# Regrouping the second attention's loop, and the outer dimension of its stores, in a two-layer decoder on one core

## The chip, the core and the metric

The kernel runs on one core of a Trainium2 chip, as one program for five engines: TensorE (PE: matmuls and transposes, which write the accumulator memory PSUM), VectorE (DVE), ScalarE (ACT), GpSimd (POOL) and SyncE (SP, which issues most DMAs). The engines run independently and wait for each other on semaphores only. The metric is the device time of one execution in microseconds: 431.2 us, the median of three runs (430.79 to 432.49).

## The reference

Two decoder layers over x of shape (2, 512, 128): batches b = 0 and 1, 512 tokens each. Layer 0 has a linear attention over random features, a cross-attention and a quantised feed-forward net. Layer 1 has an attention, a pooled cross term and a mixture of eight experts. The change touches layer 1's attention, which the reference computes so (16 heads of 8 channels):

```
    scale = e ** (-0.5)
    idx = jnp.arange(s, dtype=jnp.float32)
    dist_w = jnp.abs(idx[None, :] - idx[:, None]) / s
    q = (x @ Wq.T).reshape(b, s, h, d)
    k = (x @ Wk.T).reshape(b, s, h, d)
    v = (x @ Wv.T).reshape(b, s, h, d)
    attn = jnp.einsum('bqhd,bkhd->bhqk', q, k) * scale
    attn = attn * dist_w
    attn = jax.nn.softmax(attn, axis=-1)
    out = jnp.einsum('bhqk,bkhd->bqhd', attn, v).reshape(b, s, e)
...
    out = (out - mu) * jax.lax.rsqrt(var + 1e-05) * ln_gamma + ln_beta
```

Its argument is the layer-normalised x, and its result is added to x.

## The kernel before

Up to about 139 us the first layer runs. Then q and k of layer 1 are projected (L596) with the channels permuted by `by_place` on the host, so that row 64*a + 8*d + h of the result holds channel d of one head: `h` counts the eight pairs of heads, and `a` is the head's place in its pair.

**Split and stored.** So that the scores can be computed in bf16 without losing fp32's digits, q and k are each split into three bf16 parts (L941, L1300, L946, L1303: copy, residue, copy, residue). For each batch, SP stores the six pieces of 128x512 bf16 to DRAM (`qk_parts`, L333), and the parts are read back in another layout (`load_run`, L289), in three runs of 1, 2 and 3 parts and for two row ranges each; GpSimd issues the loads for the first batch's keys, SP the others. `heads` then holds, for each pair of heads, 48 rows (six terms of eight channels) at rows 0 and 64. Each load waits for the stores it reads (`parts_stored`), and each queue does its work in order: SP issues the first batch's stores, then its loads of that batch, then the second batch's stores and loads, then the experts' weights.

Meanwhile VectorE computes a one-hot matrix for the pooled term (L1316 to L1327), in its own order ahead of the loop.

**The loop.** There are 16 pairs of heads (`NPAIR`: eight for each batch) and eight tiles (`NPSTEP`) in each: tile i is 128 queries (q = 0 to 3) of one of the pair's two heads (a = 0, 1) against all 512 keys. A tile goes through five steps, each with its semaphore:

1. `scores` (TensorE, L625): one matmul for each tile, two tiles in a call, into one of banks 0 to 3 (`scores_psum`). A bank is written again when VectorE has read it (`tw_ready`).
2. L1375 (VectorE): times the distance, into `tw` (ring, eight tiles), and the row maximum into `tmax` (`tw_ready`).
3. The shift, tile minus its row maximum, in place. GpSimd (L1045) does tiles 0, 3 and 6 of each pair, VectorE (L1381) the other five.
4. `turn` (TensorE, L635): four 128x128 transposes into bank 4 or 5 (`t_psum`). It waits for the shift and for the Exp that read the bank before (`p_ready`).
5. Exp (ScalarE, L965): from that bank to `pT` (`p_ready`).

After a pair's eight tiles `values` (L649) multiplies by v, in two pieces of eight products (16 instructions) each, into bank 6 or 7; ScalarE copies the sums (`oT1`, L800), `turn_out` (L659) transposes them back, and `divide` (VectorE, L1335 and L1336) divides by the sum of the weights. In the second batch VectorE also works on the first batch's layer norm (L1363, L1364, L1341) between tiles of four pairs. Behind the loop ScalarE takes the layer norm's square root (`lno_deviation`, L954), for which it must load a table, and VectorE finishes both batches.

The order on each engine is the order in which the program's loops issue; there is no scheduler.

Of the kernel before, what the change touches and what calls it, by code (L numbers as in the profile page):

```python
# [15 lines left out]
ALU = mybir.AluOpType  # L16
# [41 lines left out]
POOL_STEPS = (0, 3, 6)  # L58


def shifted_before(i, by_pool):

    return sum(((n % NPSTEP) in POOL_STEPS) == by_pool for n in range(i))

# [44 lines left out]
def build(nc, x_in, ctx_in, ctxkT_in, xmask_in, lens_in, wqkv0_in, wqk0_in, wo0_in, rf_in, bias0_in, clips_in,  # L109
          wgu_in, wd_in, wqkv1_in, gamma_in, beta_in, win_in, bin_in, gres_in, ginit_in,  # L110
          wg_in, w1_in, w3_in, w2_in, const_in, jbits_in, out, parts_dram):
    with ExitStack() as ctx:
# [10 lines left out]
        def cst(name, rows=P):  # L123
# [143 lines left out]
            "scores_psum tw_ready shifted_pool shifted_dve oT1_ready o_psum t_psum p_ready pv_done wdb_used out1_ready lno_var lno_std x3_ready "  # L267
# [11 lines left out]
        bank = [psum[:, i, :] for i in range(8)]  # L279

# [15 lines left out]
        def _(sp):  # L296
# [52 lines left out]
        def _(pe):  # L349
# [263 lines left out]
            def scores(i):  # L613

                if i >= 4:
                    pe.wait_ge(s["tw_ready"], i - 2)
                pair, q = i // NPSTEP, (i % NPSTEP) // 2
                b, hp = divmod(pair, HP)
                if i == b * NPSTEP * HP:
# [3 lines left out]
                for a in range(2):  # L623
                    rows = slice(64 * a, 64 * a + KS)
                    pe.matmul(bank[(i + a) % 4], lhsT=heads[rows, b, 0, hp, q * P:(q + 1) * P],  # L625
                              rhs=heads[rows, b, 1, hp, :], start=True, stop=True).then_inc(s["scores_psum"], 1)

            def turn(i):
                by_pool = i % NPSTEP in POOL_STEPS

                pe.wait_ge(s["shifted_pool"] if by_pool else s["shifted_dve"], shifted_before(i, by_pool) + 1)
                if i >= 2:
                    pe.wait_ge(s["p_ready"], i - 1)
                for k in range(4):
                    last = pe.transpose(bank[4 + i % 2][:, k * P:(k + 1) * P], tw[:, i % 8, k * P:(k + 1) * P], ident)  # L635
                last.then_inc(s["t_psum"], 1)

            def values(pair, part):

                b, hp = divmod(pair, HP)  # L640
                if part == 0:
                    pe.wait_ge(s["p_ready"], NPSTEP * (pair + 1))
                    if pair >= 2:
                        pe.wait_ge(s["out1_ready"], pair - 1)
                for k in (2 * part, 2 * part + 1):
                    for u in range(2):
                        for a in range(2):
                            at = 32 * (2 * u + a)
                            last = pe.matmul(bank[6 + pair % 2][at:at + 32, 0:2 * P], lhsT=vpad[:, b * TB + k, 2 * hp + a, :],  # L649
                                             rhs=pT[:, pair % 2, a, k, :].rearrange("p (c u n) -> p u c n", c=2, u=2)[:, u],  # L650
                                             start=(k == 0), stop=(k == 3), tile_position=(0, at))
                if part == 1:
                    last.then_inc(s["pv_done"], 1)

            def turn_out(pair):

                pe.wait_ge(s["oT1_ready"], pair + 1)
                for c in range(2):
                    last = pe.transpose(bank[6 + pair % 2][:, (2 + c) * P:(3 + c) * P], oT1[:, pair % 2, c * P:(c + 1) * P], ident)  # L659
# [3 lines left out]
            scores(2)  # L663
            for i in range(0, NPSTEP * NPAIR, 2):
                pair, q = i // NPSTEP, (i % NPSTEP) // 2
# [124 lines left out]
        def _(act):  # L790
# [166 lines left out]
            for i in range(NPSTEP * (NPAIR + 1) + 2):  # L957
                pair, j = divmod(i, NPSTEP)
                if i == NPSTEP * (NPAIR + 1):
                    lno_deviation(0)  # L960
                if pair < NPAIR:
                    act.wait_ge(s["t_psum"], i + 1)
                    if pair >= 2:
                        act.wait_ge(s["pv_done"], pair - 1)
                    act.activation(pT[:, pair % 2, i % 2, :, (j // 2) * P:(j // 2 + 1) * P],  # L965
                                   bank[4 + i % 2].rearrange("p (k n) -> p k n", k=4), ACT.Exp).then_inc(s["p_ready"], 1)
                if pair >= 2 and j == 1:
                    act.wait_ge(s["pv_done"], pair - 1)
                    copy(oT1[:, pair % 2, 0:2 * P], bank[6 + pair % 2][:, 0:2 * P]).then_inc(s["oT1_ready"], 1)
# [28 lines left out]
        def _(pool):  # L998
# [42 lines left out]
            for i in range(NPSTEP * NPAIR):  # L1041
                if i % NPSTEP not in POOL_STEPS:
# [13 lines left out]
        def _(dve):  # L1056
# [272 lines left out]
            def divide(pair):  # L1329
# [3 lines left out]
                o = bank[6 + pair % 2][:, 2 * P:4 * P].rearrange("p (t a d) -> p t a d", t=TB, a=2)  # L1333
# [21 lines left out]
            for i in range(NPSTEP * NPAIR + 1):  # L1355
                pair, j = divmod(i, NPSTEP)
                if 3 <= pair < NPAIR and j == 2:
                    divide(pair - 3)

                t = pair - HP - 2  # L1360
                if 0 <= t < TB and j == 3:
# [180 lines left out]
```

## Time and profile before

| | |
|---|---|
| median of three runs | 431.2 us |
| the profiled execution, its time | 433.18 us |
| its span in the trace | 431.4 us |
| mean granted TensorE clock | 0.869 of full speed |
| PE busy | 350.3 us, 81% of the span, 2333 instructions |
| DVE busy | 327.6 us, 76%, 915 |
| ACT busy | 187.2 us, 43%, 339 |
| POOL busy | 125.0 us, 29%, 85 |
| first score of the loop to its last Exp | 166.98 to 294.30 us |

The shares are means over stages that have different limits, so they say little alone: the loop takes 127 of the 431 us, and the stretch from 139 to 167 us is the preparation of its operands. A row of a trace view gives start, duration, engine, line and operation, and in brackets how long the engine stood idle before it and what released it. A matmul's record is longer than the step to the next one, because matmuls overlap in the pipeline: what a step costs is read from the starts.

### The profile page before, as it was taken

To read this page: it belongs to the slowest core of one execution; us is meant where nothing else is said; L and a number is where in the kernel's file an instruction comes from. 1 tells how busy PE (TensorE), PEld (TensorE's weight loads), DVE (VectorE), ACT (ScalarE), POOL (GpSimd) and SP (SyncE) were. 2 spreads that over 40 slices of the span, in tenths; PEclk is the share of its full clock that TensorE was granted. 3 is DMA by queue.
4 is the path that set the end of the run, shared out by engine and by line. 5 is a ranking of instruction groups with operands and counts; after the bars stand their busy time and mean duration, and the time that the engine had idled before them with its cause. 6 is when DMAs were issued, how large, how long until landed. Compare 5 with 4: busy or idle time off the path is not lost.

```text
span 431.4 us, 6685 instructions
## 1 busy us (share of the span) xinstructions
PE 350.3 (81%) x2333; PEld 214.1 (50%) x2333; DVE 327.6 (76%) x915; ACT 187.2 (43%) x339; POOL 125.0 (29%) x85
## 2 busy tenths in 40 slices
PE   8979877871526503999999999999758799999996
PEld 3433454650113301666666665665545354554996
DVE  4998874878688764999999999995962665655665
ACT  4687535651521601556555565564123243443000
POOL 5500003320000113666766667660023123100000
PEclk9999977996555855899999999999555899999999
DMA  8100000000000153494000000000000000000001
GB/s 245 61 2 2 0 2 1 2 2 0 0 0 1 53 102 96 112 258 115 2 1 2 2 3 2 2 1 2 0 2 0 1 1 2 0 2 0 2 2 49
DMA packets 10768, 12.12 MB, mean 28 GB/s; under 512 B 1412, under 2 KB 9583, under 8 KB 10351
## 3 DMA queue, kind: packets, MB, share of 16 engines
q1 hardware_dynamic: 10079, 10.68, 9.1%
q0 software_dynamic: 224, 0.79, 0.9%
q8 instruction: 19, 0.31, 0.3%
q10 hardware_dynamic: 432, 0.23, 0.2%
q14 instruction: 14, 0.11, 0.1%
HBM read 9.59 MB, written 2.10 MB: 27 GB/s over the span
## 4 chain that ended last, share of the span: by engine, by line
PE 61%; DVE 21%; DMA 5%; ACT 5%; issue 3%; POOL 3%; SPq 0%; DVEq 0%; POOLq 0%; ACTq 0%
PE psum L735 14%; PE psum L635 12%; PE psum L748 7%; PE psum L649 6%; PE psum L625 4%; DMA qk_parts<-arena 3%; POOL ring L1045 2%; PE psum L399 2%; PE psum L717 2%; PE psum L356 2%; PE psum L410 2%; PE psum L429 2%; DVE ring L1375 2%; PE psum L596 1%; DVE y L1084 1%
## 5 line engine op out<-in xcount | busy, mean ns | idle before, releaser
L965 ACT ACTIVATE big<-psum 128x512 f32<-128x512 f32 x128 | 70.3, 595 | 72.2 <-PE psum L635 71.6
L1045 POOL TENSOR_SCALAR ring<-ring,tmax 128x512 f32<-128x512 f32 x48 | 83.2, 1736 | 47.1 <-DVE tmax L1375 47.0
L1375 DVE CUSTOM_DVE_ANT_0 ring<-psum,const 128x512 f32<-128x512 f32 x128 | 86.2, 683 | 12.8 <-PE psum L625 12.8
L635 PE MATMUL psum<-const,ring 128*128 128x128 f32 x512 | 73.1, 285 | 1.9 <-POOL ring L1045 1.5
L635 PEld LDWEIGHTS psum<-const,ring 128*128 128x128 f32 x512 | 56.0, 143 | 20.1 <-issue 15.2
L735 PE MATMUL psum<-big,arena 128*128 128x512 f32 x128 | 62.0, 625 | 0.3 <-DVE big L1429 0.3
L1381 DVE TENSOR_SCALAR ring<-ring,tmax 128x512 f32<-128x512 f32 x80 | 40.1, 501 | 0.0
L625 PE MATMUL psum<-big 48*128 48x512 bf16 x128 | 25.9, 404 | 15.5 <-DMA big<-qk_parts 14.5
L994 ACT ACTIVATE sg<-psum 128x512 f32<-128x512 f32 x32 | 19.1, 597 | 42.7 <-PE psum L735 41.6
L735 PEld LDWEIGHTS psum<-big,arena 128*128 128x128 f32 x128 | 24.3, 202 | 23.6 <-issue 23.5
L1051 POOL TENSOR_TENSOR big<-y,sc 128x1024 f32<-128x1024 f32 x8 | 16.2, 2030 | 65.4 <-PE psum L717 36.6
L649 PE MATMUL psum<-big,vpad 128*32 128x256 f32 x512 | 34.1, 385 | 0.0
L800 ACT ACTIVATE big<-psum 128x512 f32<-128x512 f32 (+3 forms) x34 | 21.7, 642 | 24.8 <-PE psum L565 8.7
L1036 POOL TENSOR_TENSOR big<-big,nmx 128x616 f32<-128x616 f32 x8 | 9.7, 1216 | 62.1 <-DVE nmx L1233 62.1
L1429 DVE TENSOR_TENSOR big<-psum,sg 128x512 f32<-128x512 f32 x24 | 16.5, 690 | 12.5 <-ACT sg L994 12.3
L1438 DVE SCALAR_TENSOR_TENSOR x<-psum,smask,x 128x128 f32<-128x128 f32 x64 | 18.0, 344 | 10.4 <-PE psum L748 10.4
L625 PEld LDWEIGHTS psum<-big 48*128 48x128 bf16 x128 | 6.1, 93 | 34.3 <-issue 29.7
L289 POOL DMA_DIRECT2D big<-qk_parts x6 | 3.3, 552 | 65.9 <-DMA qk_parts<-arena 65.9
L748 PEld LDWEIGHTS psum<-w,big 128*128 128x128 f32 x192 | 21.6, 192 | 0.5 <-issue 0.5
L748 PE MATMUL psum<-w,big 128*128 128x128 f32 x192 | 21.6, 275 | 0.0
L649 PEld LDWEIGHTS psum<-big,vpad 128*32 128x32 f32 x512 | 13.4, 109 | 10.9 <-issue 4.5
L800 ACT ACTIVATE yT<-psum 128x512 f32<-128x512 f32 x12 | 7.1, 595 | 20.7 <-PE psum L356 17.1
(239 smaller groups left out, 546.7 us busy)
## 6 DMA issues: line engine op xcount, KB each, us to landing
arena<-in_w SPq DMA_DIRECT2D x2, 1024.0 KB, 11.4
qk_parts<-arena SPq DMA_DIRECT2D x12, 128.0 KB
big<-qk_parts SPq DMA_DIRECT2D x6, 192.0 KB
big<-qk_parts SPq DMA_DIRECT2D x6, 128.0 KB
x<-in_x SPq DMA_DIRECT2D x2, 256.0 KB, 3.5
out_x<-x SPq DMA_DIRECT2D x2, 256.0 KB, 2.3
const<-in_const SPq DMA_DIRECT2D x1, 486.5 KB
wqkv<-in_wqkv SPq DMA_DIRECT2D x2, 192.0 KB, 4.0
```

The lines of the kernel that those rows point to most:

```text
L625: pe.matmul(bank[(i + a) % 4], lhsT=heads[rows, b, 0, hp, q * P:(q + 1) * P], rhs=heads[rows, b, 1, hp, :], start=True, stop=True).then_in ...
L635: last = pe.transpose(bank[4 + i % 2][:, k * P:(k + 1) * P], tw[:, i % 8, k * P:(k + 1) * P], ident)
L649: last = pe.matmul(bank[6 + pair % 2][at:at + 32, 0:2 * P], lhsT=vpad[:, b * TB + k, 2 * hp + a, :], rhs=pT[:, pair % 2, a, k, :].rearrang ...
L735: last = pe.matmul(bank[2 + 2 * (g % 3) + w], lhsT=ww[:, e, c * P:(c + 1) * P], rhs=ysT[:, e % 2, b * S:(b + 1) * S], start=True, stop=True)
L748: last = pe.matmul(bank[2 * (e % 4) + b][:, (t % TB) * D:(t % TB + 1) * D], lhsT=hmoe[e][:, c, t * P:(t + 1) * P], rhs=w2[:, e, c, :], sta ...
L800: return act.activation(o, i, ACT.Copy)
L965: act.activation(pT[:, pair % 2, i % 2, :, (j // 2) * P:(j // 2 + 1) * P], bank[4 + i % 2].rearrange("p (k n) -> p k n", k=4), ACT.Exp).th ...
L994: act.activation(sg[:, u, :], bank[2 + 2 * (g % 3)], ACT.Silu).then_inc(s["silu_ready"], 1)
L1045: pool.tensor_scalar(tw[:, i % 8, :], tw[:, i % 8, :], tmax[:, i % 8:i % 8 + 1], None, ALU.subtract).then_inc(s["shifted_pool"], 1)
L1375: dve.tensor_tensor_reduce(out=tw[:, i % 8, :], in0=bank[i % 4], in1=cst("dist")[:, at:at + S], scale=1.0, scalar=-3.0e38, op0=ALU.mult, o ...
L1381: dve.tensor_scalar(tw[:, o, :], tw[:, o, :], tmax[:, o:o + 1], None, ALU.subtract).then_inc(s["shifted_dve"], 1)
L1438: ins = dve.scalar_tensor_tensor(x[:, t, :], bank[2 * (e % 4) + b][:, (t % TB) * D:(t % TB + 1) * D], smask[:, t, e:e + 1], x[:, t, :], AL ...
```

## The change

- The stores of the parts have 64 rows outside and the two places of a pair inside, where they had two outside and 64 inside. `by_place` permutes the channels accordingly (row 16*d + 2*h + a), so DRAM holds the same layout and the loads are unchanged.
- The loop works in groups of four tiles (`NG`). TensorE issues the scores of the next group's four tiles, then the four tiles' transposes, then either all the products of the pair before (`values`, one piece) or the transposes back.
- The transposes go round three banks, 4 to 6; the sums are in bank 7 (bank 0 for the last pair).
- Of a pair's eight shifts GpSimd does tiles 0, 4 and 6, ScalarE tiles 1 and 5, VectorE tiles 2, 3 and 7. ScalarE's gives maximum minus tile, and the Exp of such a tile has scale -1.
- VectorE does the four maxima of a group, then the group's shifts, then a division or the layer norm's pieces.

```diff
+SHIFT_BY = ("pool", "act", "dve", "dve", "pool", "act", "pool", "dve")
+NG = 4
...
-                        sp.dma_start(parts_dram[b, w, :, n if w == 0 else 2 - n].rearrange("a d h n -> a (d h) n"),
+                        sp.dma_start(parts_dram[b, w, :, n if w == 0 else 2 - n].rearrange("a d h n -> (d h) a n"),
                                      part[:, w, n, b * S:(b + 1) * S]).then_inc(parts_stored[b][n], 16)
...
+                for i in range(NG * n, NG * n + NG, 2):
+                    q = (i % NPSTEP) // 2
+                    if n:
+                        pe.wait_ge(s["tw_ready"], i - 2)
...
-                if i >= 2:
-                    pe.wait_ge(s["p_ready"], i - 1)
+                if i >= 3:
+                    pe.wait_ge(s["p_ready"], i - 2)
...
             scores(0)
-            scores(2)
-            for i in range(0, NPSTEP * NPAIR, 2):
-                pair, q = i // NPSTEP, (i % NPSTEP) // 2
-                if i + 4 < NPSTEP * NPAIR:
-                    scores(i + 4)
-                turn(i)
-                turn(i + 1)
-                if pair >= 1 and q in (1, 3):
-                    values(pair - 1, q // 2)
-                if pair >= 2 and q == 2:
-                    turn_out(pair - 2)
-            values(NPAIR - 1, 0)
-            turn_out(NPAIR - 2)
-            values(NPAIR - 1, 1)
+            for n in range(2 * NPAIR):
+                if n + 1 < 2 * NPAIR:
+                    scores(n + 1)
+                for i in range(NG * n, NG * n + NG):
+                    turn(i)
+                if n >= 2 and n % 2 == 0:
+                    values(n // 2 - 1)
+                if n >= 2 and n % 2 == 1:
+                    turn_out(n // 2 - 1)
+            values(NPAIR - 1)
             turn_out(NPAIR - 1)
...
+            def shift(i):
+                act.wait_ge(s["tw_ready"], i + 1)
+                act.activation(tw[:, i % 8, :], tw[:, i % 8, :], ACT.Identity, scale=-1.0,
+                               bias=tmax[:, i % 8:i % 8 + 1]).then_inc(s["shifted_act"], 1)
...
+            for n in range(2 * NPAIR + 1):
+                for m in range(NG):
+                    if n:
+                        exp_turned(NG * (n - 1) + m)
+                    if n < 2 * NPAIR and SHIFT_BY[(NG * n + m) % NPSTEP] == "act":
+                        shift(NG * n + m)
+                if n >= 3 and n % 2 == 1:
+                    copy_out((n - 3) // 2)
+            lno_deviation(0)
+            copy_out(NPAIR - 1)
...
+            for n in range(2 * NPAIR):
+                pair = n // 2
+                for i in range(NG * n, NG * n + NG):
+                    largest(i)
+                for i in range(NG * n, NG * n + NG):
+                    if SHIFT_BY[i % NPSTEP] == "dve":
...
+                if n % 2 == 0 and pair >= 2:
+                    divide(pair - 2)
...
-        return w.reshape(D, HP, 2, DH8).transpose(0, 2, 3, 1).reshape(D, D)
+        return w.reshape(D, HP, 2, DH8).transpose(0, 3, 1, 2).reshape(D, D)
```

TensorE in the loop, one pair in the middle, before (L625 scores, L635 transposes of tiles, L649 values, L659 transposes back):

```order
L649 MATMUL psum<-big,vpad 32x256 x8
L625 MATMUL psum<-big 128x512 x2
L635 MATMUL psum<-const,ring 128x128 x8
L659 MATMUL psum<-const,sg 128x128 x2
L625 MATMUL psum<-big 128x512 x2
L635 MATMUL psum<-const,ring 128x128 x8
L649 MATMUL psum<-big,vpad 32x256 x8
L625 MATMUL psum<-big 128x512 x2
L635 MATMUL psum<-const,ring 128x128 x8
L625 MATMUL psum<-big 128x512 x2
L635 MATMUL psum<-const,ring 128x128 x8
```

and now (L631 scores, L641 transposes, L656 values, L665 transposes back):

```order
L631 MATMUL psum<-big 128x512 x4
L641 MATMUL psum<-const,ring 128x128 x16
L656 MATMUL psum<-big,vpad 32x256 x16
L631 MATMUL psum<-big 128x512 x4
L641 MATMUL psum<-const,ring 128x128 x16
L665 MATMUL psum<-const,sg 128x128 x2
```

The same matmuls stand in six runs a pair instead of eleven.

ScalarE from its last copy ahead of the loop, before (L965 Exp, L800 copies):

```order
L800 ACTIVATE vpad<-psum 128x64x8 x2
L965 ACT_TABLE_LOAD
L965 ACTIVATE big<-psum 128x4x128 x18
L800 ACTIVATE sg<-psum 128x256
L965 ACTIVATE big<-psum 128x4x128 x8
```

and now (L961 its shift, L969 Exp, L802 copies):

```order
L802 ACTIVATE vpad<-psum 128x64x8 x2
L961 ACTIVATE ring<-ring,tmax 128x512
L969 ACT_TABLE_LOAD
L969 ACTIVATE big<-psum 128x4x128 x2
L961 ACTIVATE ring<-ring,tmax 128x512
L969 ACTIVATE big<-psum 128x4x128 x4
L961 ACTIVATE ring<-ring,tmax 128x512
L969 ACTIVATE big<-psum 128x4x128 x4
L961 ACTIVATE ring<-ring,tmax 128x512
L969 ACTIVATE big<-psum 128x4x128 x2
L802 ACTIVATE sg<-psum 128x256
```

Each shift stands behind two Exps of the group before, the copy of the sums behind a whole group of Exps, and the table load behind the first shift.

SP's queue from the first batch's stores on, before:

```order
L333 DMA qk_parts<-arena 2x64x512 x6
L289 DMA big<-qk_parts 8x4096 x2
L289 DMA big<-qk_parts 16x4096 x2
L289 DMA big<-qk_parts 24x4096 x2
L333 DMA qk_parts<-arena 2x64x512 x6
```

and now:

```order
L338 DMA qk_parts<-arena 64x2x512 x6
L294 DMA big<-qk_parts 8x4096 x2
L294 DMA big<-qk_parts 16x4096 x2
L294 DMA big<-qk_parts 24x4096 x2
L338 DMA qk_parts<-arena 64x2x512 x6
```

Only the stores' outer dimension differs, 64 for 2.

## Rows read from the trace of the kernel before

**Rows 1.** Windows: each engine's busy time in a stretch, granted clock, DMA share.

```profile
core 0: us, PE busy (x) PEld busy (x) DVE busy (x) ACT busy (x) POOL busy (x), PEclk, DMA share, GB/s
...
145.00:147.00 2.00, 0.41 (x4) 0.22 (x2) 1.83 (x5) 1.96 (x4) 0.00 (x0) 1.00 0.14 48
...
161.00:163.00 2.00, 0.00 (x0) 0.00 (x0) 0.00 (x0) 0.00 (x0) 0.85 (x2) 0.50 0.73 197
...
210.00:218.00 8.00, 7.98 (x79) 4.95 (x77) 7.67 (x26) 4.91 (x10) 5.50 (x4) 1.00 0.01 2
...
258.00:266.00 8.00, 7.86 (x74) 4.84 (x74) 7.93 (x28) 4.68 (x10) 5.18 (x3) 1.00 0.01 2
```

**Rows 2.** Timeline ahead of the loop: start, duration, what, idle before and releaser.

```profile
139.06 10.67 SPq L333 DMA_DIRECT2D qk_parts<-arena  x6
...
142.14 1.29 DVE L1303 TENSOR_TENSOR arena<-arena 128x512 bf16<-128x512 f32 x2 [0.68 <-ACT arena L800]
...
157.81 0.48 DVE L1327 TENSOR_SCALAR onehot<-tmp,const 77x512 f32<-77x512 f32 x1
...
166.98 1.04 PE L625 MATMUL psum<-big 48*128 48x512 bf16 x4 [14.55 <-DMA big<-qk_parts]
167.60 0.69 DVE L1375 CUSTOM_DVE_ANT_0 ring<-psum,const 128x512 f32<-128x512 f32 x1 [9.31 <-PE psum L625]
...
168.21 0.69 DVE L1375 CUSTOM_DVE_ANT_0 ring<-psum,const 128x512 f32<-128x512 f32 x1
...
168.97 0.61 PE L625 MATMUL psum<-big 48*128 48x512 bf16 x2 [0.95 <-DVE tmax L1375]
```

**Rows 3.** Timeline of TensorE in the loop, and its last values.

```profile
201.12 0.39 PE L625 MATMUL psum<-big 48*128 48x512 bf16 x2
...
205.25 1.09 PE L635 MATMUL psum<-const,ring 128*128 128x128 f32 x8
206.18 0.38 PE L659 MATMUL psum<-const,sg 128*128 128x128 f32 x2
206.49 0.39 PE L625 MATMUL psum<-big 48*128 48x512 bf16 x2
206.81 1.09 PE L635 MATMUL psum<-const,ring 128*128 128x128 f32 x8
207.84 1.07 PE L649 MATMUL psum<-big,vpad 128*32 128x256 f32 x16
208.84 0.39 PE L625 MATMUL psum<-big 48*128 48x512 bf16 x2
...
293.59 1.93 PE L649 MATMUL psum<-big,vpad 128*32 128x256 f32 x32
```

**Rows 4.** Chain that ended last, in the second batch: start, duration, what.

```profile
250.62 1.00 PE psum L649 x16
...
258.66 1.00 PE psum L649 x16
```

**Rows 5.** DMAs: issue durations (min/median/max ns), times to landing, the output's issue.

```profile
L333 SPq DMA_DIRECT2D qk_parts<-arena x12: 483/2020/4037, 139.1 to 171.6; - x12
...
DMA to landing us min/median/max: 4.0/5.4/7.0
...
out_x<-x SPq DMA_DIRECT2D x2, 256.0 KB, 2.3
```

**Rows 6.** Durations: two groups (busy us, mean ns), GpSimd's shift (min/median/max ns).

```profile
L1381 DVE TENSOR_SCALAR ring<-ring,tmax 128x512 f32<-128x512 f32 x80 | 40.1, 501 | 0.0
...
L873 ACT ACTIVATE big<-ring,const 128x512 f32<-128x512 f32 x16 | 11.3, 707 | 0.0
...
L1045 POOL TENSOR_SCALAR ring<-ring,tmax x48: 1568/1736/1900, 168.4 to 290.3; 128x512 f32<-128x512 f32 x48
```

**Rows 7.** Timeline of ScalarE at the loop's end.

```profile
293.21 1.09 ACT L965 ACTIVATE big<-psum 128x512 f32<-128x512 f32 x2 [0.32 <-PE psum L635]
...
295.13 1.28 ACT L954 ACT_TABLE_LOAD   x1
```

More of the change, by code:

```diff
@@ L57, with shifted_before @@
 NPSTEP = 8
-POOL_STEPS = (0, 3, 6)
-def shifted_before(i, by_pool):
-    return sum(((n % NPSTEP) in POOL_STEPS) == by_pool for n in range(i))
+SHIFT_BY = ("pool", "act", "dve", "dve", "pool", "act", "pool", "dve")
+NG = 4
+def shifted_before(i, by):
+    return sum(SHIFT_BY[n % NPSTEP] == by for n in range(i))
 SEL_J = 16
@@ L279, in build, with sums_bank @@
         bank = [psum[:, i, :] for i in range(8)]
+        def sums_bank(pair):
+            return bank[7 if pair < NPAIR - 1 else 0]
         def load_run(queue, b, w, run, done):
@@ L622, in scores @@
                         pe.wait_ge(heads0_by_pool, 2 * len(TERM_RUNS) * 16)
[L623 to L626, printed above, removed]
+                for i in range(NG * n, NG * n + NG, 2):
+                    q = (i % NPSTEP) // 2
+                    if n:
+                        pe.wait_ge(s["tw_ready"], i - 2)
+                    for a in range(2):
+                        rows = slice(64 * a, 64 * a + KS)
+                        pe.matmul(bank[i % 4 + a], lhsT=heads[rows, b, 0, hp, q * P:(q + 1) * P],
+                                  rhs=heads[rows, b, 1, hp, :], start=True, stop=True).then_inc(s["scores_psum"], 1)
@@ L634, in turn, with values @@
                 for k in range(4):
-                    last = pe.transpose(bank[4 + i % 2][:, k * P:(k + 1) * P], tw[:, i % 8, k * P:(k + 1) * P], ident)
+                    last = pe.transpose(bank[4 + i % 3][:, k * P:(k + 1) * P], tw[:, i % 8, k * P:(k + 1) * P], ident)
                 last.then_inc(s["t_psum"], 1)
-            def values(pair, part):
+            def values(pair):
                 b, hp = divmod(pair, HP)
[L641 to L645, printed above, removed]
+                pe.wait_ge(s["p_ready"], NPSTEP * (pair + 1))
+                if pair == NPAIR - 1:
+                    pe.wait_ge(s["tw_ready"], NPSTEP * NPAIR)
+                elif pair >= 1:
+                    pe.wait_ge(s["out1_ready"], pair)
+                for k in range(4):
@@ L955, in lno_deviation, with exp_turned, copy_out @@
                                bias=cst("eps")).then_inc(s["lno_std"], 1)
-            for i in range(NPSTEP * (NPAIR + 1) + 2):
-                pair, j = divmod(i, NPSTEP)
[L959 to L967, printed above, removed]
-                    act.wait_ge(s["pv_done"], pair - 1)
-                    copy(oT1[:, pair % 2, 0:2 * P], bank[6 + pair % 2][:, 0:2 * P]).then_inc(s["oT1_ready"], 1)
+            def shift(i):
+                act.wait_ge(s["tw_ready"], i + 1)
+                act.activation(tw[:, i % 8, :], tw[:, i % 8, :], ACT.Identity, scale=-1.0,
+                               bias=tmax[:, i % 8:i % 8 + 1]).then_inc(s["shifted_act"], 1)
+            def exp_turned(i):
+                pair, j = divmod(i, NPSTEP)
+                act.wait_ge(s["t_psum"], i + 1)
+                if pair >= 2:
+                    act.wait_ge(s["pv_done"], pair - 1)
+                act.activation(pT[:, pair % 2, i % 2, :, (j // 2) * P:(j // 2 + 1) * P],
+                               bank[4 + i % 3].rearrange("p (k n) -> p k n", k=4), ACT.Exp,
+                               scale=-1.0 if SHIFT_BY[j] == "act" else 1.0).then_inc(s["p_ready"], 1)
+            def copy_out(pair):
+                act.wait_ge(s["pv_done"], pair + 1)
+                copy(oT1[:, pair % 2, 0:2 * P], sums_bank(pair)[:, 0:2 * P]).then_inc(s["oT1_ready"], 1)
+            for n in range(2 * NPAIR + 1):
[8 more added lines that the diff above has]
+            copy_out(NPAIR - 1)
             lno_deviation(1)
```

74 lines of the change are left out of this document (32 added, 42 removed).

## The prediction

> **What bounds the kernel now.** I read the stretches of the trace first, then the order of time before and inside the loop, then single durations. The loop is the second attention's: 16 pairs of heads, eight tiles each.
>
> In [rows 1] the reader is to see two things. Between 210 and 218 us TensorE is busy 7.98 of 8 us at the full clock, VectorE 7.67, ScalarE 4.91, GpSimd 5.50. So TensorE's stream of instructions sets the pace, VectorE close behind; from 258 to 266, where the layer norm's pieces are added to VectorE, it is the other way round (7.86 and 7.93). And while only the stores of the split queries and keys are running (145 to 147), the DMA engines move 48 GB/s at a share of 0.14, which is about 2.2 of 16 engines; loads, at 161 to 163, take 0.73 and move 197 GB/s. In [rows 2] the stores are issued from 139.06, the last value they need (L1303, first batch) is there at 142.14 + 1.29 = 143.43, yet TensorE gets its first score at 166.98, after 14.55 us of waiting for the loads that read the stores back. Six stores are 6 x 131 KB = 786 KB, at 48 GB/s 16.4 us: that is the stretch from 139 to past 155, with the loads behind it. VectorE is through with what stands ahead of the loop at 157.81 + 0.48 = 158.29 and then idles 9.31 us, to 167.60.
>
> The pace in the loop [rows 3]: the scores of two tiles at 201.12, the same place one pair later at 208.84, so 7.72 us a pair. With the layer norm's pieces it is 258.66 - 250.62 = 8.04 us [rows 4], four pairs.
>
> **The change part by part.**
>
> *Stores with 64 rows outside.* The amount, the count and the queue stay; the outer dimension goes from 2 to 64. The nearest row for a store that isn't held to two rows is the output's, with 128 rows: 256 KB landed 2.3 us after issue [rows 5], so 128 KB takes no longer. SP then needs at least 0.483 us an issue [rows 5] and isn't held up by full queues (the median there is 2.020): the last store of the first batch is issued by about 143.9 and landed by 146.4. The loads of the last run follow on SP's and GpSimd's queues; they take 4.0 to 7.0 us from issue to landing [rows 5], so they are there at 151 to 154.5 with about 1 us for issuing two each. SP's stores of the second batch, ready by then, come in between; even 3 us more of that would end before 158.29. What is late next is therefore VectorE: its first pass over a tile starts at 158.3 for 167.60, **-9.3 us**. That is also the most this part can give. At the least I take 7 us, for loads that land 2 us too late.
>
> *TensorE's steps in groups of four.* The same instructions, in longer runs of one kind [rows 3]. Eight transposes of the tiles and two of another kind behind them: 206.18 - 205.25 = 0.93 for eight when transposes follow, 207.84 - 206.81 = 1.03 when another kind follows. Two scores take 206.81 - 206.49 = 0.32; a second two at once behind them add 1.04 - 0.61 = 0.43 at half the clock [rows 2], so 0.21 at the full one. Eight products with the values (16 instructions): 208.84 - 207.84 = 1.00; sixteen in one piece take 1.93 as one record [rows 3], where one piece's record is 1.07, so 1.86 to the next step. A pair before: 4 x 0.32 + 4 x 1.03 + 2 x 1.00 + 0.31 for the two transposes back (206.49 - 206.18) = 7.7, the 7.72 seen. After: scores 2 x (0.32 + 0.21) = 1.06, transposes 2 x (0.93 + 1.03) = 3.92, values 1.86, transposes back 0.23 (two more in a run, 0.93/8 each): **7.07**.
>
> *Does anything else come last?* VectorE has 7.67/8 x 7.72 = 7.40 a pair and loses two shifts, at most 2 x 0.50 [rows 6]: 6.4 to 6.6. ScalarE has 4.91/8 x 7.72 = 4.74 and gets two shifts of 128x512 that aren't in the trace; the nearest row of this engine, from and to the on-chip memory and with an operand for each row, is L873's, 0.707; below it stands VectorE's own shift at 0.50. So 5.7 to 6.2, and I take 6.2. The compiled order has one table load in the loop, so these shifts bring no others. GpSimd keeps three shifts, 3 x 1.736 = 5.2. None reaches 7.07, but the groups add waits. The second scores of a group need the fourth tile of the group before read. From a group's first scores VectorE needs about 0.4 to start, 3 x 0.61 + 0.69 for four tiles (the step from 167.60 to 168.21 [rows 2]) and about 0.1 back: 3.0. TensorE, in the group without values, has 0.21 + 0.32 + 1.96 + 0.23 + 0.21 = 2.93 of its own in that time. So it waits about 0.1 once a pair; in the group with values it has 4.5 and waits for nothing, also not where VectorE puts two shifts and a division (1.2) ahead of its four tiles. GpSimd's second shift in the odd group ends at 2 x 1.74 + 1.1 = 4.6 behind the first scores, and the tile that needs it is turned at about the same time; its longest, 1.900 [rows 6], would add 0.1 or 0.2 a pair. I take **7.17 a pair**, with 7.07 below and 7.72 above, the latter if every seam that is saved comes back as a wait.
>
> ScalarE's shift stands in its queue behind an Exp of the group before, and TensorE waits for it one tile later than for GpSimd's; the third transpose bank lets TensorE run a tile further ahead, so I cost this at nothing; it is covered as long as ScalarE's 6.2 stays under 7.1.
>
> Nine pairs gain 7.72 - 7.17 = 0.55, four gain 8.04 - 7.17 = 0.87: 4.95 + 3.5 = **-8.4 us**. The three at the ends, one of them at half the clock, I take at nothing. That the clock is low when the loop begins doesn't change: [rows 2] show the half clock's 0.61 for two scores, and the loop begins out of an idle stretch in both.
>
> *Tail.* The last Exp ends at 293.21 + 1.09 = 294.30; the copy of the pair before comes behind it, and the table load for the layer norm's root only at 295.13 [rows 7]. In the new order that copy is done a group earlier, so the load begins at 294.3: **-0.8 us**. The last pair's products, now in one piece, and their copy end beside VectorE's sums for the first batch.
>
> Sum: 9.3 + 8.4 + 0.8 = 18.5 us. The profiled execution took 433.2 us (span 431.4), so it would be 414.7. The runs' median, 431.2, lies 2.0 under that execution; taken from it, **412.7 us**.
>
> **A rule that speaks against it.** VectorE's shifts (L1381) take 0.501 on average over 80, beside a GpSimd that is busy 5.50 of 8 us [rows 1, 6]: they don't wait for its 1.74 us shifts. The Trainium skill, SBUF — State Buffer, "SBUF: two separate sides", says that VectorE and GpSimd share a pair of ports as an exclusive lock, and that whoever comes second is blocked for the whole instruction; such a shift would be of the kind that takes the lock. By that rule the shifts, which now come bunched while GpSimd works, could cost their whole wait; the trace of before doesn't agree with it. It is rival 3.
>
> **Rivals.**
>
> 1. *The seams come back as waits.* TensorE stays at 7.7 a pair, now waiting for ScalarE's shift or for GpSimd's second one. For it: VectorE's 6.6 and the groups' latencies leave little room in the odd group. Against it: the sums above. Only the store and the tail gain, and nothing on the loop: 431.2 - 10.1 = 421.1. Half of it gives 417. Chance 0.17.
> 2. *The stores stay slow*, or the loads come last anyway, and the loop still begins near 167: 431.2 - 9.2 = 422.0. For it: 64 rows aren't in the trace. Against it: loads with 24 rows run at 0.73 of the engines. Chance 0.05.
> 3. *VectorE's shifts wait behind GpSimd's*, in each group before the next four tiles. At an average wait of half a shift, 0.87, 48 shifts cost 42 us on VectorE; its slack is 16 x (7.17 - 6.5) = 11, so the loop loses 31: 444 us, slower than before. It decides from a wait of (18.5 + 11)/48 = 0.6 us each. Against it: the mean of 0.501. Chance 0.04.
>
> **How the numbers follow.** My forecast, both gains within about 3 us of the sum, gets 0.70; rival 1 in whole or in half 0.17, rival 2 0.05, rival 3 0.04; 0.04 is left for a larger gain (no wait at all: 16 x 0.65 = 10.4 on the loop, 410.7). The range goes from 409.5, that bound and a us for the ends, to 420, into rival 1. 0.5% is about 2.2 us, what a measurement can tell here. Faster: forecast, rivals 1 and 2 and the rest, less a little for mixed cases, 0.94; within 0.02; slower 0.04.
>
> **What would show it.** Six stores with a DMA share far over 0.14, landed before 148; VectorE's first pass of the loop directly behind L1327's successor, near 158.3, TensorE's scores waiting for no DMA after that. A pair in 7.1 to 7.3, TensorE busy throughout, sixteen transposes in about 2.0. ScalarE's shifts near 0.7, no table load among them. The table load of the tail directly behind the last Exp. It would be wrong if TensorE showed idle time ahead of its transposes, released by GpSimd or ScalarE, of over 0.3 us a group, or if the loads landed after 158.

## The result and the profile after

The changed kernel takes **412.74 us**, median of four runs (411.82 to 413.84), against 431.4 for four runs of the kernel before (430.79 to 432.49): ratio 0.957, 95% interval 0.953 to 0.960. The forecast was 412.7. That the total met it so closely is partly chance: two terms were mis-sized, and stretches that the change doesn't touch ran faster in the profiled execution.

That execution took 413.84 us (span 412.0; before 431.4), at a mean granted clock of 0.892 (before 0.869). The milestones of the two traces divide the 19.4 us between them:

| stretch | before | after | gain | forecast |
|---|---|---|---|---|
| up to the end of the one-hot matrix on VectorE | 158.29 | 157.39 | 0.9 | 0 |
| from there to VectorE's first pass of the loop | 9.31 | 0.90 | 8.4 | 9.3 |
| from that pass to the last Exp's end | 126.70 | 119.78 | 6.9 | 8.4 |
| from there to the experts' scores (`sc`) | 26.44 | 25.48 | 1.0 | 0.8 |
| from there to the end | 110.66 | 108.45 | 2.2 | 0 |

The first and the last row are unchanged code. In the first the granted clock was 1.00 in a stretch where it was 0.77 before (60 to 80 us); in the last it is back at 1.00 from 314 us, 10 us behind `sc`, where before it was 0.78 to 0.90 from 330 to 350, 9 to 29 us behind it. The last row came out at 107.9 with the stores alone changed and at 110.6 and 110.3 in two variants below, so it goes with the execution and not with the edit. The three rows between hold what the change gives in these traces: 16.3 us for the 18.5 forecast.

**Start.** The timeline of the changed kernel (start, duration, what, idle before and releaser), which answers to [rows 2] and, in its last lines, to [rows 7]:

```profile
138.11 5.44 SPq L338 DMA_DIRECT2D qk_parts<-arena  x6
...
148.06 1.02 POOL L294 DMA_DIRECT2D big<-qk_parts  x2 [2.75 <-DMA qk_parts<-arena]
...
156.91 0.48 DVE L1344 TENSOR_SCALAR onehot<-tmp,const 77x512 f32<-77x512 f32 x1
...
157.67 1.03 PE L631 MATMUL psum<-big 48*128 48x512 bf16 x4 [6.13 <-DMA big<-qk_parts]
...
158.29 0.69 DVE L1377 CUSTOM_DVE_ANT_0 ring<-psum,const 128x512 f32<-128x512 f32 x1 [0.90 <-PE psum L631]
...
276.00 2.06 ACT L969 ACTIVATE big<-psum 128x512 f32<-128x512 f32 x4 [0.17 <-PE psum L641]
...
278.09 1.28 ACT L956 ACT_TABLE_LOAD   x1
```

Six stores are issued in 5.44 us instead of 10.67, and VectorE's idle time ahead of the loop falls from 9.31 to 0.90. At the end the table load starts 0.03 us behind the last Exp, not 0.83. The transfers of two lines, the stores and below them the loads (min/median/max ns of an issue, first and last start; then us from issue to landing), answer to [rows 5]:

```profile
L338 SPq DMA_DIRECT2D qk_parts<-arena x12: 518/601/612, 138.1 to 151.8; - x12
...
DMA to landing us min/median/max: 2.0/5.6/8.7
...
L294 POOL DMA_DIRECT2D big<-qk_parts x6: 494/524/737, 142.2 to 148.6; - x6
...
DMA to landing us min/median/max: 2.4/6.5/9.0
```

No store's issue takes over 0.61 us (before up to 4.04). But the loads that GpSimd issues last, at 148.6, land 9.0 us later, at 157.5, where the forecast had 151 to 154.5. They wait for the sixth store, which landed at 147.5, 4.6 us after its issue (the first four took 2.1), so they were issued about 1.2 us later than forecast, and then took longer too. They come 0.15 us behind the one-hot matrix and decide the start, not VectorE.

**Loop.** Windows (busy time of each engine, granted clock, DMA share): the stores, then the stretch shown in [rows 1], one pair, and one pair with the layer norm's pieces:

```profile
139.00:140.00 1.00, 0.92 (x5) 0.61 (x3) 0.18 (x1) 0.64 (x2) 0.00 (x0) 0.65 0.37 131
...
210.00:218.00 8.00, 8.00 (x83) 5.57 (x82) 7.65 (x24) 6.58 (x13) 5.43 (x4) 1.00 0.01 3
201.71:208.91 7.20, 7.20 (x77) 4.88 (x78) 6.85 (x22) 5.84 (x11) 4.68 (x4) 1.00 0.01 2
237.68:245.31 7.63, 7.32 (x77) 4.88 (x78) 7.49 (x26) 5.84 (x11) 4.68 (x4) 1.00 0.00 0
```

In the first of these windows the stores run at a share of 0.37 and 131 GB/s, which is one whole store in a us; before they ran at 0.14 and 48 GB/s. A steady pair takes 7.20 us and TensorE is busy in all of it. Its steps, in the chain that ended last (start, duration, what), which answers to [rows 3] and [rows 4]:

```profile
201.71 0.54 PE psum L631 x4
202.25 1.99 PE psum L641 x16
204.25 0.22 PE psum L665 x2
204.46 0.59 PE psum L631 x4
205.05 1.99 PE psum L641 x16
207.04 1.86 PE psum L656 x32
208.91 0.32 PE psum L631
```

The forecast's terms were 1.06 (here 0.54 + 0.59), 3.92 (2 x 1.99), 0.23 (0.22) and 1.86 (1.86), and 0.1 of waiting that isn't there. The pairs with the layer norm's pieces were put at the same 7.17; they take 7.63. The timeline of VectorE and TensorE through one of them, from a shift of an odd group to the same shift a pair later:

```profile
237.02 0.73 DVE L1389 TENSOR_SCALAR ring<-ring,tmax 128x512 f32<-128x512 f32 x1
237.68 0.28 DVE L1396 BATCH_NORM_STATS2 stats<-tmp 128x6 f32<-128x128 f32 x1
...
238.48 0.68 DVE L1377 CUSTOM_DVE_ANT_0 ring<-psum,const 128x512 f32<-128x512 f32 x1
...
240.92 0.88 DVE L1389 TENSOR_SCALAR ring<-ring,tmax 128x512 f32<-128x512 f32 x2
241.06 0.10 PEld L631 LDWEIGHTS psum<-big 48*128 48x128 bf16 x2 [0.60 <-DVE tmax L1377]
241.06 0.39 PE L631 MATMUL psum<-big 48*128 48x512 bf16 x2 [0.31 <-ACT big L969]
...
244.65 0.73 DVE L1389 TENSOR_SCALAR ring<-ring,tmax 128x512 f32<-128x512 f32 x1
```

VectorE goes through the whole cycle without waiting for another engine (busy 7.49 of 7.63): from start to start it takes 0.66 for the shift, 0.80 for the norm, 2.44 for four passes, 0.80 for two shifts, 0.37 for the division, 2.56 for four passes, together 7.63. TensorE's second scores wait at 241.06. The trace names an Exp as their releaser, but ScalarE's work is the same as in a steady pair; the scores start 0.14 behind VectorE's fourth pass, which ends at 240.92, and the load of their weights (PEld) is put down to VectorE. VectorE is the bound here.

One shift takes 0.73, the two others 0.88 together (0.40 and 0.48). GpSimd is working during the first and done before the others (timeline of a steady pair):

```profile
199.28 3.11 POOL L1062 TENSOR_SCALAR ring<-ring,tmax 128x512 f32<-128x512 f32 x2 [2.05 <-DVE tmax L1377]
...
201.06 0.73 DVE L1389 TENSOR_SCALAR ring<-ring,tmax 128x512 f32<-128x512 f32 x1
...
204.52 0.88 DVE L1389 TENSOR_SCALAR ring<-ring,tmax 128x512 f32<-128x512 f32 x2
```

The three engines' shifts over the loop (min/median/max ns, first and last start) answer to [rows 6]:

```profile
L1062 POOL TENSOR_SCALAR ring<-ring,tmax x48: 1560/1566/1572, 159.1 to 274.5; 128x512 f32<-128x512 f32 x48
...
L1389 DVE TENSOR_SCALAR ring<-ring,tmax x48: 479/483/737, 160.7 to 274.7; 128x512 f32<-128x512 f32 x48
...
L961 ACT ACTIVATE ring<-ring,tmax x32: 713/722/752, 159.6 to 273.5; 128x512 f32<-128x512 f32 x32
```

All 16 VectorE shifts that begin beside one of GpSimd's take 0.731 to 0.737, and the 32 others 0.479 to 0.485, those beside one of ScalarE's among them. GpSimd's is 0.17 us shorter than before (median 1.736): before, a VectorE shift was already running when 47 of the 48 began, and these took 1.72 to 1.90; now none is. ScalarE's, which the trace of before didn't show, is 0.72 for an assumed 0.707.

### The profile page after: what moved, and what is told of

It is laid out like the page before. It is cut to its first block, busy times and chain, and to the rows that moved or that the text cites. A ratio compares the mean times of both kernels' runs of the same rounds, so it can differ in the third digit from the quotient of the medians.

```text
span 412.0 us, 6684 instructions
## 1 busy us (share of the span) xinstructions
PE 337.7 (82%) x2332; PEld 212.0 (51%) x2333; DVE 318.2 (77%) x883; ACT 205.7 (50%) x371; POOL 116.5 (28%) x85
## 4 chain that ended last, share of the span: by engine, by line
PE 62%; DVE 22%; ACT 7%; DMA 4%; issue 3%; POOL 1%; SPq 0%; DVEq 0%; ACTq 0%; POOLq 0%
PE psum L641 14%; PE psum L737 14%; PE psum L750 7%; PE psum L656 7%; PE psum L631 4%; DVE y L1101 2%; DMA big<-qk_parts 2%; PE psum L404 2%; PE psum L719 2%; PE psum L415 2%; PE psum L434 2%; DVE stats L1084 2%; ACT big L969 1%; PE psum L361 1%; DMA qk_parts<-arena 1%
## 5 line engine op out<-in xcount | busy, mean ns | idle before, releaser
L1062 POOL TENSOR_SCALAR ring<-ring,tmax 128x512 f32<-128x512 f32 x48 | 74.8, 1566 | 52.1 <-DVE tmax L1377 52.1
L1377 DVE CUSTOM_DVE_ANT_0 ring<-psum,const 128x512 f32<-128x512 f32 x128 | 80.6, 686 | 5.4 <-PE psum L631 5.4
L969 ACT ACTIVATE big<-psum 128x512 f32<-128x512 f32 x128 | 69.2, 594 | 16.2 <-PE psum L641 14.9
L641 PE MATMUL psum<-const,ring 128*128 128x128 f32 x512 | 68.1, 284 | 0.0
L641 PEld LDWEIGHTS psum<-const,ring 128*128 128x128 f32 x512 | 56.7, 144 | 14.8 <-issue 10.4
L737 PE MATMUL psum<-big,arena 128*128 128x512 f32 x128 | 60.1, 609 | 0.3 <-DVE big L1448 0.3
L802 ACT ACTIVATE big<-psum 128x512 f32<-128x512 f32 (+3 forms) x34 | 21.7, 642 | 24.5 <-PE psum L570 8.7
L961 ACT ACTIVATE ring<-ring,tmax 128x512 f32<-128x512 f32 x32 | 23.1, 723 | 17.7 <-DVE tmax L1377 17.7
L656 PE MATMUL psum<-big,vpad 128*32 128x256 f32 x512 | 30.9, 382 | 0.5 <-ACT big L969 0.5
L631 PE MATMUL psum<-big 48*128 48x512 bf16 x128 | 22.0, 405 | 8.9 <-DMA big<-qk_parts 6.1
L1389 DVE TENSOR_SCALAR ring<-ring,tmax 128x512 f32<-128x512 f32 x48 | 25.8, 566 | 0.6
L656 PEld LDWEIGHTS psum<-big,vpad 128*32 128x32 f32 x512 | 15.0, 109 | 11.5 <-ACT big L969 3.3
L802 ACT ACTIVATE yT<-psum 128x512 f32<-128x512 f32 x12 | 7.1, 595 | 18.6 <-PE psum L361 15.0
```

The lines of the kernel that those rows point to most:

```text
L631: pe.matmul(bank[i % 4 + a], lhsT=heads[rows, b, 0, hp, q * P:(q + 1) * P], rhs=heads[rows, b, 1, hp, :], start=True, stop=True).then_inc( ...
L641: last = pe.transpose(bank[4 + i % 3][:, k * P:(k + 1) * P], tw[:, i % 8, k * P:(k + 1) * P], ident)
L656: last = pe.matmul(sums_bank(pair)[at:at + 32, 0:2 * P], lhsT=vpad[:, b * TB + k, 2 * hp + a, :], rhs=pT[:, pair % 2, a, k, :].rearrange(" ...
L737: last = pe.matmul(bank[2 + 2 * (g % 3) + w], lhsT=ww[:, e, c * P:(c + 1) * P], rhs=ysT[:, e % 2, b * S:(b + 1) * S], start=True, stop=True)
L802: return act.activation(o, i, ACT.Copy)
L961: act.activation(tw[:, i % 8, :], tw[:, i % 8, :], ACT.Identity, scale=-1.0, bias=tmax[:, i % 8:i % 8 + 1]).then_inc(s["shifted_act"], 1)
```

## The experiments

Unless another kernel is named, an edit is made to the changed kernel. Ratios are to runs of the kernel before on the same chip, with 95% intervals. "Loop" is from VectorE's first pass to the last Exp's end: 126.7 before, 119.8 after.

**The stores alone, in the kernel before.** The old loop stays.

```diff
-                        sp.dma_start(parts_dram[b, w, :, n if w == 0 else 2 - n].rearrange("a d h n -> a (d h) n"),
+                        sp.dma_start(parts_dram[b, w, :, n if w == 0 else 2 - n].rearrange("a d h n -> (d h) a n"),
...
-        return w.reshape(D, HP, 2, DH8).transpose(0, 2, 3, 1).reshape(D, D)
+        return w.reshape(D, HP, 2, DH8).transpose(0, 3, 1, 2).reshape(D, D)
```

> The kernel before with the new stores alone (64 rows outside, channels permuted to match), the loop as it was. Theory A (the stores bring the loop's begin forward, and that gain is independent of the loop): VectorE's first pass of the loop starts 8 to 9.5 us earlier than in the kernel before, the loop keeps 7.72 and 8.04 us a pair, and the time is 431.4 - 8.4 = 423.0, within 2 us for stretches where TensorE's clock falls differently. Rival B (the store's gain is given back in the loop, whose loads of the second batch and experts' weights now run beside it): the loop's first pairs take longer and the time is over 426.

Measured: 422.68 us, ratio 0.982 [0.978, 0.986]. Timeline:

```profile
158.91 1.03 PE L625 MATMUL psum<-big 48*128 48x512 bf16 x4 [5.67 <-DMA big<-qk_parts]
...
159.53 0.69 DVE L1375 CUSTOM_DVE_ANT_0 ring<-psum,const 128x512 f32<-128x512 f32 x1 [0.44 <-PE psum L625]
```

Idle ahead of the loop 0.44 for 9.31, so 8.9 us; the loop is as it was (127.1), a pair takes 7.71.

**The loop alone**: the changed kernel with the two lines above put back.

> The changed kernel with the old stores (two rows outside), so the loop begins late again. Theory A: 16 pairs at 7.19 and, with the layer norm's pieces, 7.63 us, 6.9 us less in the loop and 1.0 less behind it: 431.4 - 7.9 = 423.5, within 2 us. Rival B (the new loop's gain needs the early begin, or the 2 us that the profile of the changed kernel gains in the experts belong to the loop): over 426, or under 421.

Measured: 422.79 us, ratio 0.981 [0.976, 0.985]. VectorE idles 9.16 us ahead of the loop, as before; the loop takes 119.3, a pair 7.19. The two ratios multiply to 0.963; the whole change has 0.957 [0.953, 0.960], and 0.959 [0.955, 0.962] when it was timed again below. Within these intervals the two parts add up without helping or hindering each other.

**ScalarE's shifts back on VectorE.**

```diff
-SHIFT_BY = ("pool", "act", "dve", "dve", "pool", "act", "pool", "dve")
+SHIFT_BY = ("pool", "dve", "dve", "dve", "pool", "dve", "pool", "dve")
```

> The changed kernel with ScalarE's two shifts a pair given back to VectorE (five on VectorE, three on GpSimd). Theory A: groups of four alone are not enough, VectorE then becomes the bound: busy 6.85 us a pair now, and 2 x 0.48 to 0.73 more is 7.8 to 8.3, so a pair takes 7.9 to 8.3 us and the time is 424 to 430. Rival B (the longer runs on TensorE give the gain by themselves, VectorE has room enough): a pair takes at most 7.3 and the time is 413 to 415.

Measured: 422.88 us, ratio 0.982 [0.978, 0.987]. Windows of a steady pair and of one with the norm:

```profile
213.40:221.01 7.61, 7.32 (x75) 4.87 (x76) 7.58 (x24) 4.51 (x9) 4.93 (x3) 1.00 0.01 3
244.64:253.05 8.41, 7.38 (x74) 4.86 (x75) 8.31 (x27) 4.52 (x9) 4.92 (x3) 1.00 0.00 1
```

VectorE becomes the bound, at 7.61 a pair, and the loop takes 127.0: the regrouping without the moved shifts gains nothing over the old loop. The reverse, ScalarE's shifts in the old loop, was not run, so what they would give alone is not shown. The theory held, its size was a little high (7.9 to 8.3 expected): two shifts cost VectorE 0.73 a pair here, since in a run a shift's step is 0.40, less than its record.

**The values in two pieces**, each behind two tiles' transposes.

```diff
+                split = n >= 2 and n % 2 == 0
...
-                if n >= 2 and n % 2 == 0:
-                    values(n // 2 - 1)
+                    if split and i % NG == 1:
+                        values(n // 2 - 1, range(0, 2))
+                if split:
+                    values(n // 2 - 1, range(2, 4))
```

> The changed kernel with each pair's values in two pieces again, one behind the second and one behind the fourth tile of the group, everything else the same. Theory A (TensorE's step from one kind of matmul to another costs time, 0.14 for the values and 0.10 for the transposes that they part): a pair takes 7.43 instead of 7.19 us, 15 x 0.24 = 3.6 more, 416.3. Rival B (seams cost nothing, the gain came from VectorE's lighter load): 7.2 us a pair and 412.5 to 413.

Measured: 417.57 us, ratio 0.969 [0.964, 0.974]. The chain:

```profile
199.38 1.02 PE psum L641 x8
200.40 1.00 PE psum L657 x16
201.40 1.02 PE psum L641 x8
202.42 1.00 PE psum L657 x16
```

1.02 + 1.00 + 1.02 + 1.00 stand where the changed kernel has 1.99 + 1.86: 0.19 a pair for two seams more. The nine steady pairs take 7.38 for 7.19; the four with the norm stay at 7.63, as VectorE sets them. So the loop is 2.0 us longer (121.8) and not the 3.6 expected: the theory held, its size was too high. The terms that the forecast took from starts of steps are shown one by one. The rest of the distance between the two traces lies outside the loop: in this execution the one-hot matrix was done 1.0 us later, and the experts took 110.6 for 108.45.

**Only two transpose banks.**

```diff
-                if i >= 3:
-                    pe.wait_ge(s["p_ready"], i - 2)
+                if i >= 2:
+                    pe.wait_ge(s["p_ready"], i - 1)
...
-                               bank[4 + i % 3].rearrange("p (k n) -> p k n", k=4), ACT.Exp,
+                               bank[4 + i % 2].rearrange("p (k n) -> p k n", k=4), ACT.Exp,
```

> The changed kernel with the transposes going round two banks as before, not three. Theory A (the third bank matters where ScalarE's shift stands ahead of an Exp: two Exps and a shift are 1.7 us in a row, and with two banks the third transpose must wait for the first of them): one wait of 0.3 to 0.7 in each group, a pair takes 7.8 to 8.4 us and the time is 422 to 432. Rival B (a tile's Exp is always done before its bank's next turn): 7.2 us a pair, 412.5 to 413.5.

Measured: 429.05 us, ratio 0.995 [0.992, 0.998]; the loop takes 132.5, a pair 8.12. The timeline of one group, up to its values:

```profile
209.93 1.09 PE L641 MATMUL psum<-const,ring 128*128 128x128 f32 x8
...
210.62 1.09 ACT L969 ACTIVATE big<-psum 128x512 f32<-128x512 f32 x2 [0.56 <-PE psum L641]
...
211.36 1.12 PE L641 MATMUL psum<-const,ring 128*128 128x128 f32 x8 [0.34 <-ACT big L969]
...
212.41 1.93 PE L656 MATMUL psum<-big,vpad 128*32 128x256 f32 x32
```

Four tiles' transposes take 2.48 us (209.93 to 212.41) instead of 1.99, because TensorE waits 0.34 for an Exp in the middle of each group; there are two groups a pair. The size is the one expected, the reason is not: ScalarE stood idle for 0.56 before that Exp, so no shift of its own held it up. With two banks the third tile's transposes wait for the first tile's Exp, which can begin only when that tile is transposed, at 210.62; the second tile's transposes are over before it ends. The groups of four do need the third bank: without it the new loop is slower than the old one, whose two banks sufficed for pairs of tiles.

**The second batch's stores held back** until the first batch's loads have landed.

```diff
+                if b == 1:
+                    sp.wait_ge(heads_loaded[0], 2 * len(TERM_RUNS) * 16)
+                    sp.wait_ge(heads0_by_pool, 2 * len(TERM_RUNS) * 16)
```

> The changed kernel, but SP issues the second batch's stores only when the first batch's loads have landed. Theory A (in the changed kernel these loads come last, at 157.54, 9.0 us after their issue, because the second batch's six stores run beside them from 148.67 on): they land in about 5 us, near 153.5; TensorE's first scores come then, VectorE starts the loop directly behind its one-hot matrix instead of 0.90 us later, and the time falls by 0.9 to about 411.8, which is inside what a run varies. Rival B (the loads are slow for themselves, with 12 of the engines at best): they still land 9 us after their issue and nothing changes.

Measured: 414.80 us, ratio 0.963 [0.959, 0.967]. My theory A fell:

```profile
157.50 1.83 SPq L341 DMA_DIRECT2D qk_parts<-arena  x3
...
157.58 1.04 PE L634 MATMUL psum<-big 48*128 48x512 bf16 x4 [6.23 <-DMA big<-qk_parts]
```

With no store beside them the last loads land at 157.5 as before. The windows from 150 to 156 us show what they then have of the DMA engines:

```profile
150.00:152.00 2.00, 0.89 (x2) 0.14 (x1) 1.86 (x4) 0.00 (x0) 0.00 (x0) 0.50 0.81 98
152.00:154.00 2.00, 0.00 (x0) 0.00 (x0) 1.93 (x4) 0.00 (x0) 0.00 (x0) 0.50 0.64 147
154.00:156.00 2.00, 0.00 (x0) 0.00 (x0) 1.93 (x4) 0.00 (x0) 0.00 (x0) 0.50 0.71 164
```

A share of 0.64 to 0.81 at 98 to 164 GB/s, by themselves, and in the two us ahead, from 148 to 150, 1.07 and 0.92 at 131 and 98 GB/s. So the second batch's stores don't hold the loads up; why they move no faster stays open.

**TensorE kept at work ahead of the loop**, to begin it at the full clock: eleven extra matmuls on data that isn't used, into a bank that is free.

```diff
+            for _ in range(11):
+                pe.matmul(bank[5], lhsT=ident_bf[:, :], rhs=wguT[:, 0:512], start=True, stop=True)
```

> The changed kernel with eleven more matmuls (bf16, 128 x 512, into a bank that is free, their result unused) on TensorE ahead of the loop's first scores, where it idles 6.1 us for the loads. Theory A (the loop's first 9 us run at the 1.2 GHz level because TensorE idled before, and cost about 2 us more than at 2.4 GHz): the granted clock is up before 163 instead of at 167, and the loop's first pairs take 1 to 1.5 us less, so 411.5. Rival B (the clock follows the work in the loop alone, or the extra matmuls end later than the loads and push the first scores): the clock still rises about 9 us into the loop, and the time is 412.7 or up to 1 us more.

Measured: 414.20 us, ratio 0.962 [0.957, 0.966]; the loop takes 119.8, as without it. The windows:

```profile
159.00:161.00 2.00, 0.61 (x4) 0.14 (x4) 1.23 (x4) 0.00 (x0) 0.09 (x1) 1.00 0.71 231
161.00:163.00 2.00, 0.70 (x4) 0.20 (x4) 2.00 (x8) 1.53 (x2) 1.47 (x1) 0.73 0.86 156
163.00:165.00 2.00, 2.00 (x11) 1.77 (x10) 2.00 (x7) 1.07 (x2) 0.87 (x1) 0.50 1.10 139
...
169.00:171.00 2.00, 2.00 (x18) 1.29 (x16) 2.00 (x7) 2.00 (x5) 0.84 (x1) 1.00 1.05 187
```

The clock is at 1.00 when the first scores run, but TensorE then is busy 0.61 and 0.70 of 2 us while it waits for the first tiles, and the clock falls to 0.50 and is up again only from 169, some 9 us into the loop, as in the changed kernel (up from 167, 9 us into its loop). The first two pairs take 7.38 and 7.60 us, as without the extra matmuls (7.38 and 7.63). So theory A fell: a full clock at the first scores did not last through the loop's own first waits. The trace is 1.8 us longer than the changed kernel's, which lies ahead of the loop and not in it: the one-hot matrix was done 1.95 us later, at 159.34, and over all the runs that ranges from 157.1 to 159.4.

**A third shift for ScalarE**, tile 7's: the one of 0.73 us that stands ahead of the layer norm's pieces.

```diff
-SHIFT_BY = ("pool", "act", "dve", "dve", "pool", "act", "pool", "dve")
+SHIFT_BY = ("pool", "act", "dve", "dve", "pool", "act", "pool", "act")
```

> The changed kernel with tile 7's shift on ScalarE too (three each on ScalarE and GpSimd, two on VectorE). Theory A (in the four pairs with the layer norm's pieces VectorE is last in the odd group: 7.63 us a pair, VectorE busy 7.49 of it): without this shift, 0.73 there, those pairs take 7.2 as the others do, 4 x 0.43 = 1.7 less, about 411; the other pairs stay at 7.19, and ScalarE, busy 5.84 of 7.20, carries 0.72 more. Rival B (those pairs are held by ScalarE, whose Exps the chain names there): with one more shift on ScalarE they take 7.9 or more, and the time is over 414.

Measured: 412.28 us, ratio 0.957 [0.953, 0.961]. The window of a pair with the norm:

```profile
242.26:249.46 7.20, 7.20 (x76) 4.89 (x76) 6.85 (x24) 6.33 (x14) 4.67 (x3) 1.00 0.00 0
```

It takes 7.20 like the others, with TensorE busy throughout, and the loop 118.1, 1.7 less. That VectorE set these four pairs is shown. Its total is close to the changed kernel's, so both were timed again on one chip:

> The changed kernel itself, once more on the same chip as the next kernel, to see whether the two can be told apart. Both theories: 412 to 413.5 us, about 0.957 of the kernel before, a layer-norm pair of 7.6 us.

> The changed kernel with the last odd tile's shift on ScalarE too, timed again. Theory A (VectorE's pass sets the four layer-norm pairs, 0.41 us each above the others): 1.6 us under the changed kernel, 411 us, ratio about 0.953. Theory B (what the loop gains there is lost behind it, because the second batch's last products and the experts start in another clock): no difference that can be told, 412 to 413.

Measured: the changed kernel 414.88 us (413.49 to 416.64, six runs), ratio 0.959 [0.955, 0.962]; with the third shift 412.23 (410.73 to 415.29, six runs), ratio 0.953 [0.950, 0.957]. The loops are 119.7 and 118.0, a pair with the norm 7.63 and 7.20. The gain inside the loop is certain, the one of the total likely: 2.6 us between the medians here, 0.5 us between the first ones, and the intervals still overlap. It is the best version that was run.

## Why the prediction was right, and where it was not

- **Stores, -9.3.** The mechanism is right: 8.4 us here, 8.9 with the stores alone. The mis-sized step is "they take 4.0 to 7.0 us from issue to landing [rows 5], so they are there at 151 to 154.5": they took 9.0 and landed at 157.5. About 1.2 us of that came earlier: the last store was not there by 146.4 but at 147.5, 4.6 us after its issue and with the first loads on their way beside it, where the forecast had 2.3 from the output's row. "What is late next is therefore VectorE" fails by 0.15 us, and that the cost is small is luck: VectorE's own end happened to be that near.
- **A steady pair, 7.17.** Measured 7.20. The steps add up to 7.19 for the 7.07 forecast (scores 0.07 over, transposes 0.06), and the 0.1 of waiting that was added to them isn't there. That TensorE's own steps set the pair is right; that the two errors cancel is luck. That a step has its price from the next step's start, and that switching between kinds of matmul costs about 0.1 each time, is shown by the values in two pieces.
- **Four pairs with the norm, -3.5.** The step that failed is "VectorE ... loses two shifts, at most 2 x 0.50 ... None reaches 7.07". I never summed VectorE for these pairs: from [rows 1] it had 7.93/8 x 8.04 = 7.97, and at the most 1.0 less is 7.0, within waiting of TensorE. And it lost less: a steady pair went from 7.40 to 6.85, not 6.4 to 6.6, since a moved shift saves its step of 0.40 and not its record of 0.501, and one that stayed rose from 0.48 to 0.73. So 7.97 became 7.49 busy in a cycle of 7.63: 1.6 us for four pairs, not 3.5. That is more than the loop was short of (6.9 for 8.4): nine steady pairs gave 4.7 for 4.95, and the other 0.6 lies outside these thirteen, where the forecast put nothing. A third shift on ScalarE brings 1.7 us of it back.
- **ScalarE's queue, at nothing.** Right in size: TensorE is busy in all of a steady pair. The third bank that the forecast named is needed, since with two a pair takes 0.92 longer; but what it saves is the wait for the first tile's Exp, with ScalarE idle ahead of it, and not a wait in ScalarE's queue.
- **Tail, -0.8.** 0.80 in the table load's start (0.83 behind the last Exp before, 0.03 after), 1.0 to the experts' scores.
- **The total.** 16.3 us of mechanism plus 3.1 in unchanged stretches, where the granted clock was higher, made the two traces' 19.4. The medians differ by 18.7. I can't say how much of that is luck of the executions; the two parts alone, at ratios of 0.982 and 0.981, would make it about 16, and by the medians on their own chip (9.1 and 8.9) 18.0.

**The rivals.** Seams that come back as waits: no, TensorE is busy in all of a steady pair; two banks or five shifts on VectorE would have made it true. Slow stores: no; the first four land 2.1 us after their issue, and though the loads do come last, it is at 157.5 and not near 167.

VectorE's shifts behind GpSimd's: in part, and here the prediction misread the trace of before. Its "they don't wait for its 1.74 us shifts" rests on a mean of 0.501, which hides that 14 of the 80 took 0.57 to 0.82, and that all 14 ended 0.28 us behind the end of the GpSimd shift that ran when they began. One of them (GpSimd ends at 172.69, VectorE at 172.97):

```profile
170.95 1.74 POOL L1045 TENSOR_SCALAR ring<-ring,tmax 128x512 f32<-128x512 f32 x1 [0.98 <-DVE tmax L1375]
...
172.40 0.57 DVE L1381 TENSOR_SCALAR ring<-ring,tmax 128x512 f32<-128x512 f32 x1
```

All 14 began 1.03 us or more behind GpSimd's start; one that began 0.95 behind it took 0.49 and wasn't held up. In the changed kernel the 16 shifts in question begin 0.23 behind it and end 0.96 behind it, 0.60 ahead of GpSimd's end; with five shifts on VectorE they begin 0.12 behind it, take 0.85, and end at the same 0.96. So a shift that begins early waits for a point inside GpSimd's, and not for its end; what that point is stays open. By the rule in the Trainium skill, SBUF — State Buffer, "SBUF: two separate sides", whoever comes second is blocked for the whole instruction: the trace of before agrees for the late beginners, but the changed kernel's shifts lose 0.25 us and not the 1.34 that GpSimd still had to go. The loss is under the 0.6 from which the rival decides, but it isn't nothing, and it falls on the engine that bounds the pairs with the norm.

## What to carry to other kernels

Sum every engine anew for each kind of iteration, not for the usual one alone: work moved off the second-busiest engine is worth its step in a run, not its record, and the iterations with extra work turn to another bound first. A mean over 80 records doesn't show a wait that strikes 14 of them: look at their spread. Longer runs of one kind on TensorE need buffers of the same length behind them; count the banks and the shifts together with the regrouping, since either missing here gave the whole gain away. Where a late transfer is repaired, ask for the landing time of the next one from a stretch as crowded as it will be, not from an idle one.

## What was not expected of the hardware

A VectorE shift of 128x512 on the on-chip memory took 0.48 us alone. Begun 0.23 or 0.12 us into one of GpSimd's it took 0.73 or 0.85, and ended 0.96 us behind GpSimd's start in both cases; begun late in one, it ended 0.28 us behind GpSimd's end. GpSimd's took 1.57 at every one of 48 in the changed kernel, where none of VectorE's was running at its start, and 1.72 to 1.90 at 47 of 48 before, where one was. With eleven matmuls ahead of the loop the granted clock was 1.00 at the first scores; TensorE was then busy 0.61 and 0.70 us in two stretches of 2 us, and from 163 us the clock was 0.50.
